# Four graph layers on one core: the wide RMS scale goes through DRAM instead of through TensorE

## Chip, cores and metric

One core of a Trainium2 chip runs the whole program. The metric is the device time of one execution in microseconds (us). The kernel before took 1296.66 us (median of three runs, 1295.83 to 1296.98).

## What is computed

128 graphs of 128 nodes with 128 features pass through four layers, each added to its input: `x = x + layer(relu(layernorm(x)), adj)`. The first is a convolution over the nodes, an affinity product and a gated unit, the second a gated neighbour sum with an ELU, the third a layer norm, a neighbour sum and two products. The change lies in the fourth:

```python
neighbor_sum = jnp.einsum('bnm,bmd->bnd', adjacency, x)
agg = epsilon * x + neighbor_sum
h = jnp.einsum('bnd,dh->bnh', agg, W1) + b1          # 128 -> 512
h = jax.nn.silu(_rmsnorm(h, rms_weight))             # h * rsqrt(mean(h*h) + 1e-6) * w
out = jnp.einsum('bnh,hd->bnd', h, W2) + b2          # 512 -> 128
```

The mean of squares needs one number for each node and graph. The kernel keeps `h` with the 512 hidden features on the partitions, in four chunks of 128, and the nodes along the free dimension. The scale `rsqrt(...)` of a node must therefore stand on every partition: a tile `rms_wide` of 128 partitions by 4 graphs by 128 nodes, the same row on each.

## The kernel before

Graphs go in 32 groups of four. Each elementwise instruction covers a tile of 128 by 512 (four graphs). The work of a group is cut into stages N (first norm), A1, A2 (layer one), B1 (layer two), B2 (layer three) and C (layer four), and the stages run shifted against each other: in turn t stage A1 works on group t-1, A2 on t-2, B1 on t-3, B2 on t-4 and C on t-5. There are 37 turns, counted from 0. Stage C runs in turns 5 to 36; all stages from A1 on are present in turns 5 to 32; A1 is missing in 33, A2 from 34, B1 in 35, B2 in 36.

There is no scheduler. Each engine has a function `turn` in which its instructions are written in a fixed order, and the engines are tied by semaphores alone. An instruction that waits holds up everything behind it on its engine.

The parts that the change touches, all of stage C:

- PE (TensorE). `split_product(..., "W1", ...)` makes hidden chunks 1, 0, 2 and 3 into banks 7, 6, 4 and 1, chunk 3 last (L555). Then come the transpose of h1n for B1 (L561), five taps of the convolution, the transpose of h2nn (L570), the last tap and the products `hom_het` of B1 (L581, L585). After these, four products of `square` with a column of ones (L592) give the sum of squares of each node into bank 1. Further on, after the products `se`, `W_t`, `hom` and six more for the gates and layer three, four products with the identity (L641) spread `rms_scale` over all partitions into bank 0. The last products of the turn are those with W2, which take `silu[0]` to `silu[3]` (L686 to L702). The matmuls stand in the profile on the lines of helpers: L372 `per_graph`, L378 `turned`, L384 to L386 the three parts of a split product.
- DVE (VectorE). In order, from the middle of the turn: `agg_lo` (L1028), the normalising of h1n, h0n, h2nn (L973), `c_hi` (L1060), `nmp_lo` (L1066), `h1_lo` (L1072, waits for h1 from ACT), `c_lo` (L1077), `message` (L1081), `conv_sum` (L1087), `f_hom` (L1095, L1096), `mean_square` (L1101), `conv_sum` again (L1107), `h_col_lo` (L1113), `left` (L1120), `gate_tanh` (L1126), `hom` (L1132, L1137), `mix` (L1142), `x_conv_lo` (L1149), `mix` (L1154), then the scaling of three hidden chunks by `rms_wide` (L1161), `elu_neg` (L1167) and the first two `silu` (L1172).
- POOL (GpSimd). `pair` (L1328), then `rms_scale = mean_square ** -0.5` (L1333, waits for `mean_square`), and behind it `x2_h2` (L1338), `adj_eps` (L1342), `x3_b2` (L1347) and `pair_lo` (L1352).
- ACT (ScalarE) copies bank 0 to `rms_wide` (L855). It also turns PE's transposed h1n into `h1` (L817, L818).
- SP issues all transfers: per turn one group of `x_in`, `adj` and `adj_rows`, and the store of `result`.

The variable names in the profile lose their numbers: `h_lo` is h0_lo, h1_lo by line, `x_h` is x2_h2, `x_b` is x3_b2, `perceptron` holds `square` and the hidden chunks.

Of the kernel before, what the change touches and what calls it, by code (L numbers as in the profile page):

```python
# [32 lines left out]
P = 128  # L33
GRAPHS = 128
PER = 4
# [80 lines left out]
def graph_layers(nc, d_x, d_adj, d_adj_rows, d_weights, d_split, d_columns, d_rows, d_out):  # L116
    with ExitStack() as ctx:
# [202 lines left out]
        rms_wide_done, rms_wide_ready = signal("rms_wide_done"), signal("rms_wide_ready")  # L320
# [7 lines left out]
        def _(sp):  # L328
# [6 lines left out]
            def turn(t):  # L335
# [18 lines left out]
                if t.C.real:  # L354
                    if t.C.past(0): sp.wait_ge(result_ready, t.C.upto())
                    sp.dma_start(d_out[:, t.C.at(), :, :],
                                 result[:, :, :]).then_inc(stored, 16)
# [6 lines left out]
        def _(pe):  # L364
# [91 lines left out]
            def turn(t):  # L456
# [89 lines left out]
                if g.real:  # L546
# [8 lines left out]
                    split_product(bank[1][:, :, :], "W1", 3 * P, agg_hi[:, :, :], agg_lo[:, :, :]).then_inc(hidden_done[3], 1)  # L555
                g = t.B1
# [29 lines left out]
                g = t.C  # L586
                if g.real:

                    pe.wait_ge(square_ready, g.upto())
                    pe.wait_ge(hidden_ready[3], g.upto())  # L590
                    for b in range(PER):
                        last = pe.matmul(bank[1][:, 0, b:b + 1], square[:, b, :], ones[:, 0:1],  # L592
                                         start=True, stop=True, skip_group_check=True)
                    last.then_inc(rms_done, 1)
                g = t.A1
                if g.real:
                    pe.wait_ge(h0_ready, g.upto())
                    pe.wait_ge(h0_lo_ready, g.upto())
                    if t.C.past(0): pe.wait_ge(hidden_ready[1], t.C.upto())
# [4 lines left out]
                if g.real:  # L604
# [6 lines left out]
                    if t.C.past(0): pe.wait_ge(mean_square_ready, t.C.upto())  # L611
# [16 lines left out]
                if g.real:  # L628
# [4 lines left out]
                    if t.C.past(0): pe.wait_ge(mean_square_ready, t.C.upto())  # L633
                    two_products(bank[1], h2_col_hi, h2_col_lo, rel_root_hi, rel_root_lo, 0)
                g = t.C
                if g.real:

                    pe.wait_ge(rms_scale_ready, g.upto())
                    if t.B1.past(0): pe.wait_ge(f_het_ready, t.B1.upto())
                    if g.past(1): pe.wait_ge(rms_wide_ready, g.upto(1))  # L640
                    per_graph(bank[0], lambda b: rms_scale[:, b:b + 1].to_broadcast([P, P]),  # L641
                              lambda b: identity[:, :]).then_inc(rms_wide_done, 1)
# [28 lines left out]
                if g.real:  # L671
# [3 lines left out]
                    if t.C.past(0): pe.wait_ge(rms_wide_ready, t.C.upto())  # L675
# [32 lines left out]
        def _(act):  # L708
# [15 lines left out]
            def turn(t):  # L724
# [126 lines left out]
                g = t.C  # L851
                if g.real:
                    act.wait_ge(rms_wide_done, g.upto())
                    if g.past(1): act.wait_ge(scaled_ready[CHUNKS - 1], g.upto(1))
                    act.activation(rms_wide[:, :, :], bank[0][:, :, :], ACT.Copy).then_inc(rms_wide_ready, 1)  # L855
# [68 lines left out]
        def _(dve):  # L924
# [59 lines left out]
            def turn(t):  # L984
# [67 lines left out]
                if g.real:  # L1052
                    if g.past(1): dve.wait_ge(h2_turned, g.upto(1))
                    normalise(norm2b, h2nn, h2, g)
                g = t.A1
# [41 lines left out]
                g = t.C  # L1097
                if g.real:
                    dve.wait_ge(rms_done, g.upto())
                    if g.past(1): dve.wait_ge(rms_scale_ready, g.upto(1))  # L1100
                    dve.tensor_scalar(mean_square[:, :], bank[1][:, 0, 0:PER], square_bias[:, :], HID * RMS_EPS,  # L1101
                                      ALU.add, ALU.max).then_inc(mean_square_ready, 1)
# [54 lines left out]
                if g.real:  # L1157
                    for c in range(3):
                        dve.wait_ge(rms_wide_ready, g.upto())
# [9 lines left out]
                if g.real:  # L1169
# [4 lines left out]
                    dve.wait_ge(rms_wide_ready, g.upto())  # L1174
# [80 lines left out]
        def _(pool):  # L1255
# [36 lines left out]
            def turn(t):  # L1292
# [118 lines left out]
```

## Times and profile before

| | |
|---|---|
| runs | 1296.66 us median (1295.83 to 1296.98) |
| profiled execution | 1296.33 us, of it 1294.5 us from the first to the last instruction |
| granted TensorE clock, mean | 0.983 |
| PE busy | 1226.0 us, 95% |
| DVE busy | 1145.1 us, 88% |
| ACT busy | 843.0 us, 65% |
| POOL busy | 616.4 us, 48% |
| DMA | 38.29 MB, mean 30 GB/s |

The span is the time between the first and the last instruction; the execution is 1.83 us longer. The busy shares are means over filling, 28 full turns and draining. Matmuls overlap, so the time between the starts of two of them says more than the length of one.

### The profile page before, as it was taken

What the parts mean: (1) busy time and instruction counts of PE and PEld (TensorE: products, weight loads), DVE (VectorE), ACT (ScalarE), POOL (GpSimd) and SP (SyncE); (2) the same over time, 40 slices, a digit from 0 to 9 for tenths busy, and PEclk for the clock granted to TensorE, in tenths of its full rate; (3) what the DMA queues carried; (4) which work ended last, traced back from release to release, by engine and by line L of the source; (5) the groups of instructions that cost most, each with busy time, mean ns of one, the idle gap of its engine ahead of it and who ended that gap; (6) DMA issues with size and microseconds to landing.
All of it is one profiled execution on the core that took longest, in us unless ns stands there. A gap on an engine that the chain in (4) does not pass through costs nothing.

```text
span 1294.5 us, 26946 instructions
## 1 busy us (share of the span) xinstructions
PE 1226.0 (95%) x8668; PEld 1129.9 (87%) x8668; DVE 1145.1 (88%) x3106; ACT 843.0 (65%) x1734; POOL 616.4 (48%) x686
## 2 busy tenths in 40 slices
PE   2999999999999999999999999999999999999665
PEld 2988999999999999999999999999999999998555
DVE  6588999999999999999999999999999999988763
ACT  1556667677676766777667676766767767676442
POOL 4344445544544455455445545544555454444421
PEclk9999999999999999999999999999999999999877
DMA  4010001111100011111001111100011100000000
GB/s 150 1 50 25 9 26 34 34 34 34 34 16 19 34 33 34 34 34 34 9 26 34 34 34 34 34 10 26 34 34 34 33 34 26 4 23 17 9 9 17
DMA packets 19289, 38.29 MB, mean 30 GB/s; under 512 B 2256, under 2 KB 2256, under 8 KB 19024
## 3 DMA queue, kind: packets, MB, share of 16 engines
q1 hardware_dynamic: 19152, 36.57, 8.4%
q8 instruction: 73, 1.20, 0.4%
q14 instruction: 64, 0.52, 0.1%
HBM read 28.18 MB, written 8.39 MB: 28 GB/s over the span
## 4 chain that ended last, share of the span: by engine, by line
PE 83%; DVE 9%; issue 5%; ACT 1%; DMA 1%; POOL 0%; DVEq 0%; SPq 0%; POOLq 0%; ACTq 0%
PE bank L372 23%; PE bank L384 18%; PE bank L385 17%; PE bank L386 17%; PE bank L378 4%; PE bank L592 2%; DVE perceptron L1161 2%; PE bank L667 1%; DVE hom L1137 1%; DVE h0n L973 1%; DVE silu L1172 1%; DMA rows<-in_rows_dram 1%; DVE hom L1132 1%; DVE norm_stats L961 1%; DVE mix L1154 1%
## 5 line engine op out<-in xcount | busy, mean ns | idle before, releaser
L1358 POOL TENSOR_TENSOR h_less_n<-h,candidate 128x512 f32<-128x512 f32 x32 | 41.1, 1286 | 329.6 <-ACT candidate L918 329.6
L384 PE MATMUL bank<-c_hi,weights_hi 128*128 128x256 f32 (+1 forms) x544 | 163.6, 301 | 0.0
L386 PE MATMUL bank<-c_hi,weights_lo 128*128 128x256 f32 (+1 forms) x544 | 156.5, 288 | 0.0
L385 PE MATMUL bank<-c_lo,weights_hi 128*128 128x256 f32 (+1 forms) x544 | 156.1, 287 | 0.0
L372 PEld LDWEIGHTS bank<-weights,silu 128*128 128x128 f32 x1024 | 127.5, 200 | 24.8 <-DVE silu L1172 22.2
L372 PE MATMUL bank<-weights,silu 128*128 128x128 f32 x1024 | 133.8, 287 | 9.1 <-DVE silu L1172 7.7
L1275 POOL TENSOR_TENSOR norm_scale<-norm_scale,minus_half 128x4 f32<-128x4 f32 x128 | 133.9, 1046 | 10.7
L1333 POOL TENSOR_TENSOR rms_scale<-mean_square,minus_half 128x4 f32<-128x4 f32 x32 | 33.3, 1041 | 216.7 <-DVE mean_square L1101 216.7
L384 PEld LDWEIGHTS bank<-c_hi,weights_hi 128*128 128x128 f32 x544 | 103.7, 191 | 0.4 <-issue 0.3
L385 PEld LDWEIGHTS bank<-c_lo,weights_hi 128*128 128x128 f32 x544 | 103.2, 190 | 0.1
L386 PEld LDWEIGHTS bank<-c_hi,weights_lo 128*128 128x128 f32 x544 | 103.1, 190 | 0.0
L855 ACT ACTIVATE rms_wide<-bank 128x512 f32<-128x512 f32 x32 | 19.2, 599 | 98.9 <-PE bank L372 98.9
L961 DVE BATCH_NORM_STATS2 norm_stats<-x 128x6 f32<-128x128 f32 x384 | 82.3, 275 | 1.2
L384 PE MATMUL bank<-pair_hi,pairs_hi 128*128 128x256 f32 x256 | 80.3, 314 | 0.0
L385 PE MATMUL bank<-pair_lo,pairs_hi 128*128 128x256 f32 x256 | 73.4, 287 | 0.0
L372 PEld LDWEIGHTS bank<-weights,h 128*128 128x128 f32 x512 | 67.8, 193 | 6.3
L386 PE MATMUL bank<-pair_hi,pairs_lo 128*128 128x256 f32 x256 | 73.2, 286 | 0.0
L384 PE MATMUL bank<-h_hi,weights_hi 128*128 128x512 f32 (+1 forms) x160 | 70.7, 442 | 2.0 <-DVE h_lo L1021 2.0
L967 DVE BATCH_NORM_AGGREGATE norm_moments<-norm_stats 128x2 f32<-128x6 f32 x512 | 49.0, 157 | 22.9 <-DVE norm_stats L961 21.9
L372 PE MATMUL bank<-weights,h 128*128 128x128 f32 x512 | 68.3, 277 | 0.0
L1161 DVE TENSOR_TENSOR perceptron<-perceptron,rms_wide 128x512 f32<-128x512 f32 x96 | 61.8, 695 | 5.7 <-ACT rms_wide L855 5.7
L386 PE MATMUL bank<-h_hi,weights_lo 128*128 128x512 f32 (+1 forms) x160 | 63.6, 398 | 0.0
(225 smaller groups left out, 4344.0 us busy)
## 6 DMA issues: line engine op xcount, KB each, us to landing
x_in<-in_x_dram SPq DMA_DIRECT2D x32, 256.0 KB, 2.7
adj<-in_adj_dram SPq DMA_DIRECT2D x32, 256.0 KB, 3.0
adj_rows<-in_adj_rows_dram SPq DMA_DIRECT2D x32, 256.0 KB, 3.7
out_dram<-result SPq DMA_DIRECT2D x32, 256.0 KB, 2.0
perceptron<-in_split_dram SPq DMA_DIRECT2D x1, 1088.0 KB, 10.2
perceptron<-in_split_dram SPq DMA_DIRECT2D x1, 944.0 KB, 5.2
weights<-in_weights_dram SPq DMA_DIRECT2D x1, 640.0 KB, 6.3
rows<-in_rows_dram SPq DMA_DIRECT2D x1, 256.0 KB, 7.9
```

Source lines behind the costliest of these rows:

```text
L372: last = pe.matmul(out[:, b, :], lhs(b), rhs(b), start=start and b == 0, stop=stop, skip_group_check=True)
L378: last = pe.transpose(out[:, b, :], tile[:, b, :], identity[:, :])
L384: pe.matmul(out, a_hi, hi, start=start, stop=False, skip_group_check=True)
L385: pe.matmul(out, a_hi, lo, start=False, stop=False, skip_group_check=True)
L386: return pe.matmul(out, a_lo, hi, start=False, stop=stop, skip_group_check=True)
L592: last = pe.matmul(bank[1][:, 0, b:b + 1], square[:, b, :], ones[:, 0:1], start=True, stop=True, skip_group_check=True)
L961: last = dve.bn_stats(norm.stats[:, b, :], tile[:, b, :])
L967: last = dve.bn_aggr(norm.moments[:, b, :], norm.stats[:, b, :])
L1161: dve.tensor_tensor(hidden[c][:, :, :], hidden[c][:, :, :], rms_wide[:, :, :], ALU.mult).then_inc(scaled_ready[c], 1)
L1275: pool.tensor_tensor(norm.scale[:, :], norm.scale[:, :], minus_half[:, :], ALU.pow).then_inc(norm.scale_steps, 1)
L1333: pool.tensor_tensor(rms_scale[:, :], mean_square[:, :], minus_half[:, :], ALU.pow).then_inc(rms_scale_ready, 1)
L1358: pool.tensor_tensor(h_less_n[:, :, :], h0[g % 2][:, :, :], candidate[:, :, :], ALU.subtract).then_inc(h_less_n_ready, 1)
```

## The change

Three things change. The sum of squares moves on PE to right behind hidden chunk 3 and writes bank 7 instead of bank 1; `mean_square` moves on DVE to right behind the normalising of h2nn. The four products with the identity and ACT's copy are gone. In their place SP stores `rms_scale` (128 nodes by 4) to a small DRAM tensor as four rows of 128, waits for the store, and loads that row of 512 to all 128 partitions of `rms_wide`. The wait that chunk 3 of bank 1 has been read moves to the product `hom`. POOL's order stays as it is.

```diff
 SP, stage C
+    sp.wait_ge(rms_scale_ready, t.C.upto())
+    if t.C.past(2): sp.wait_ge(rms_wide_loaded, t.C.transfers(1, 2))
+    sp.dma_start(d_scale[t.C % 2, :, :].rearrange("b n -> n b"),
+                 rms_scale[:, :]).then_inc(scale_stored, 16)
+    sp.wait_ge(scale_stored, t.C.transfers(1))
+    if t.C.past(1): sp.wait_ge(scaled_ready[CHUNKS - 1], t.C.upto(1))
+    sp.dma_start(rms_wide[:, :, :], d_scale[t.C % 2, :, :].partition_broadcast(P)).then_inc(rms_wide_loaded, 16)
     if t.C.past(0): sp.wait_ge(result_ready, t.C.upto())
 PE, behind hidden chunk 3 (was behind hom_het, into bank 1, with a wait for hidden_ready[3])
+    pe.wait_ge(hidden_ready[1], g.upto())
+    for b in range(PER):
+        last = pe.matmul(bank[7][:, 0, b:b + 1], square[:, b, :], ones[:, 0:1], ...)
+    last.then_inc(rms_done, 1)
 PE, ahead of the second half of rel
-    pe.wait_ge(rms_scale_ready, g.upto())
-    per_graph(bank[0], lambda b: rms_scale[:, b:b + 1].to_broadcast([P, P]),
-              lambda b: identity[:, :]).then_inc(rms_wide_done, 1)
 ACT
-    act.wait_ge(rms_wide_done, g.upto())
-    act.activation(rms_wide[:, :, :], bank[0][:, :, :], ACT.Copy).then_inc(rms_wide_ready, 1)
 DVE, behind normalise(norm2b, ...) (was behind f_hom)
+    dve.wait_ge(rms_done, g.upto())
+    dve.tensor_scalar(mean_square[:, :], bank[7][:, 0, 0:PER], square_bias[:, :], HID * RMS_EPS,
+                      ALU.add, ALU.max).then_inc(mean_square_ready, 1)
 DVE, scaling
-    dve.wait_ge(rms_wide_ready, g.upto())
+    dve.wait_ge(rms_wide_loaded, g.transfers(1))
 POOL, rms_scale
-    if g.past(1): pool.wait_ge(rms_wide_done, g.upto(1))
+    if g.past(1): pool.wait_ge(scale_stored, g.transfers(1, 1))
```

## Rows read from the trace of the kernel before

**Rows 1.** The page, part 4: the chain that ended last, by engine.

```profile
PE 83%; DVE 9%; issue 5%; ACT 1%; DMA 1%; POOL 0%; DVEq 0%; SPq 0%; POOLq 0%; ACTq 0%
```

**Rows 2.** The waits in total: us, times, longest us.

```profile
PEld bank L372 <- DVE silu L1172: 22.2, 32, 3.4
```

**Rows 3.** Timeline of PE, a full turn: start us, us, instructions, [idle before <-releaser].

```profile
635.04 1.16 PE L372 MATMUL bank<-weights,silu 128*128 128x128 f32 x8
...
656.39 0.60 PE L378 MATMUL bank<-identity,h1n 128*128 128x128 f32 x4
...
660.87 0.95 PE L592 MATMUL bank<-ones,perceptron 128*128 128x1 f32 x8
...
663.32 0.94 PE L372 MATMUL bank<-f_hom,adj 128*128 128x128 f32 x7
```

**Rows 4.** Timeline of PE, the product that spreads the scale and its follower.

```profile
629.56 1.05 PE L372 MATMUL bank<-identity,rms_scale 128*128 128x128 f32 x8
630.37 0.37 PE L384 MATMUL bank<-rel_root_hi,h_col_hi 128*128 128x256 f32 x1
```

**Rows 5.** Timeline of DVE, end of one turn and middle of the next.

```profile
627.70 1.09 DVE L1137 TENSOR_TENSOR hom<-hom,f_het 128x512 f32<-128x512 f32 x1
628.90 1.60 DVE L1142 SCALAR_TENSOR_TENSOR mix<-gate_tanh,hom 128x512 f32<-128x512 f32 x1
630.42 1.22 DVE L1149 TENSOR_TENSOR x_conv_lo<-conv_sum,x_conv_hi 128x512 fp32r<-128x512 f32 x1
...
632.17 1.88 DVE L1161 TENSOR_TENSOR perceptron<-perceptron,rms_wide 128x512 f32<-128x512 f32 x3
...
634.31 1.28 DVE L1172 SCALAR_TENSOR_TENSOR silu<-silu,perceptron 128x512 f32<-128x512 f32 x2
...
651.15 0.69 DVE L1028 TENSOR_TENSOR agg_lo<-bank,agg_hi 128x512 fp32r<-128x512 f32 x1 [0.88 <-ACT perceptron L778]
...
657.39 0.42 DVE L1060 CAST c_hi<-c 128x512 fp32r<-128x512 f32 x1
...
658.32 0.68 DVE L1072 TENSOR_TENSOR h_lo<-h,h_hi 128x512 fp32r<-128x512 f32 x1
...
661.07 0.42 DVE L1095 TENSOR_TENSOR f_hom<-bank,deg_scale 128x256 f32<-128x256 f32 x1 [0.20 <-PE bank L386]
```

**Rows 6.** Timeline of POOL over the same time.

```profile
624.72 1.02 POOL L1333 TENSOR_TENSOR rms_scale<-mean_square,minus_half 128x4 f32<-128x4 f32 x1 [6.59 <-DVE mean_square L1101]
625.71 1.28 POOL L1338 TENSOR_TENSOR x_h<-x,h 128x512 f32<-128x512 f32 x1
626.95 1.29 POOL L1342 TENSOR_TENSOR adj_eps<-adj,eps_identity 128x512 f32<-128x512 f32 x1
628.20 1.75 POOL L1347 TENSOR_TENSOR x_b<-x,rows 128x512 f32<-128x512 f32 x1
629.91 1.18 POOL L1352 TENSOR_TENSOR pair_lo<-pair,pair_hi 128x256 fp32r<-128x256 f32 x1
...
662.15 1.02 POOL L1333 TENSOR_TENSOR rms_scale<-mean_square,minus_half 128x4 f32<-128x4 f32 x1 [6.57 <-DVE mean_square L1101]
```

**Rows 7.** Timeline of ACT, the instruction that releases h1_lo.

```profile
657.65 0.60 ACT L818 ACTIVATE h<-bank 128x512 f32<-128x512 f32 x1
```

**Rows 8.** Timeline of DVE and of POOL, turn 35.

```profile
1255.60 3.44 DVE L1161 TENSOR_TENSOR perceptron<-perceptron,rms_wide 128x512 f32<-128x512 f32 x3 [2.74 <-ACT rms_wide L855]
...
1256.16 1.74 POOL L1347 TENSOR_TENSOR x_b<-x,rows 128x512 f32<-128x512 f32 x1
```

**Rows 9.** DMA issues: count, KB each, median us from issue to landing.

```profile
adj<-in_adj_dram SPq DMA_DIRECT2D x32, 256.0 KB, 3.0
...
out_dram<-result SPq DMA_DIRECT2D x32, 256.0 KB, 2.0
```

**Rows 10.** Timeline of all engines, the last turn (36).

```profile
1280.18 1.01 POOL L1333 TENSOR_TENSOR rms_scale<-mean_square,minus_half 128x4 f32<-128x4 f32 x1 [13.82 <-DVE mean_square L1101]
...
1283.06 1.90 DVE L1161 TENSOR_TENSOR perceptron<-perceptron,rms_wide 128x512 f32<-128x512 f32 x3 [2.96 <-ACT rms_wide L855]
```

More of the change, by code:

```diff
@@ L319, in graph_layers @@
         rms_done, mean_square_ready, rms_scale_ready = signal("rms_done"), signal("mean_square_ready"), signal("rms_scale_ready")
-        rms_wide_done, rms_wide_ready = signal("rms_wide_done"), signal("rms_wide_ready")
+        scale_stored, rms_wide_loaded = signal("scale_stored"), signal("rms_wide_loaded")
         scaled_ready, silu_tanh_ready, silu_ready = signals("scaled_ready", CHUNKS), signals("silu_tanh_ready", CHUNKS), signals("silu_ready", CHUNKS)
@@ L354, in turn @@
                 if t.C.real:
+                    sp.wait_ge(rms_scale_ready, t.C.upto())
+                    if t.C.past(2): sp.wait_ge(rms_wide_loaded, t.C.transfers(1, 2))
+                    with nc.allow_non_contiguous_dma(reason="one column per graph becomes a row"):
+                        sp.dma_start(d_scale[t.C % 2, :, :].rearrange("b n -> n b"),
[3 more added lines that the diff above has]
+                    sp.dma_start(rms_wide[:, :, :], d_scale[t.C % 2, :, :].partition_broadcast(P)).then_inc(rms_wide_loaded, 16)
                     if t.C.past(0): sp.wait_ge(result_ready, t.C.upto())
@@ L555, in turn @@
                     split_product(bank[1][:, :, :], "W1", 3 * P, agg_hi[:, :, :], agg_lo[:, :, :]).then_inc(hidden_done[3], 1)
+                    pe.wait_ge(hidden_ready[1], g.upto())
+                    for b in range(PER):
+                        last = pe.matmul(bank[7][:, 0, b:b + 1], square[:, b, :], ones[:, 0:1],
+                                         start=True, stop=True, skip_group_check=True)
+                    last.then_inc(rms_done, 1)
                 g = t.B1
@@ L585, in turn @@
                     two_products(bank[6], h1_hi, h1_lo, hom_het_hi, hom_het_lo, 2).then_inc(hom_het_done, 1)
[L586 to L594, printed above, removed]
                 g = t.A1
@@ L1054, in turn @@
                     normalise(norm2b, h2nn, h2, g)
+                g = t.C
+                if g.real:
+                    dve.wait_ge(rms_done, g.upto())
+                    if g.past(1): dve.wait_ge(rms_scale_ready, g.upto(1))
+                    dve.tensor_scalar(mean_square[:, :], bank[7][:, 0, 0:PER], square_bias[:, :], HID * RMS_EPS,
+                                      ALU.add, ALU.max).then_inc(mean_square_ready, 1)
                 g = t.A1
@@ L1096, in turn @@
                     dve.tensor_tensor(f_hom[:, 2:4, :], bank[6][:, 0:PER:2, :], scale[:, 2:4, :], ALU.mult).then_inc(f_hom_ready, 1)
[L1097 to L1102, printed above, removed]
                 g = t.A2
@@ L1173, in turn @@
                                                  in1=hidden[c][:, :, :], op0=ALU.add, op1=ALU.mult).then_inc(silu_ready[c], 1)
-                    dve.wait_ge(rms_wide_ready, g.upto())
+                    dve.wait_ge(rms_wide_loaded, g.transfers(1))
                     dve.wait_ge(hidden_ready[3], g.upto())
```

16 lines of the change are left out of this document (4 added, 12 removed).

## The prediction

> **What bounds the kernel now.** I read the page first, then the waits, then the timelines of PE, DVE, POOL and ACT over one full turn, and the draining last. In the chain that ended last PE has most and DVE nearly all of the rest [rows 1]; that suggests that any microsecond taken off PE is won. The waits correct this: in each of 32 turns PE's first product with W2 stood waiting for silu[0] from DVE [rows 2]. One full turn shows how tightly: DVE's two silu start at 634.31 and take 1.28, so the first ends near 634.99, and PE starts at 635.04 [rows 3, 5]. So the turn is a ring. PE gives agg; ACT and DVE take it (DVE's agg_lo starts at 651.15 after 0.88 us without work, so each turn DVE starts afresh from PE [rows 5]); from there DVE works almost without a gap up to silu[0], for which PE waits. The period is 662.15 - 624.72 = 37.43 us between two rms_scale [rows 6]. A shorter PE helps only if DVE's way from agg_lo to silu[0] becomes shorter too. I add 37.43 to the times of the earlier turn to put all on one clock, that of the turn with agg_lo at 651.15. The three scalings of DVE then start at 669.60 and silu[0] is ready near 672.42.
>
> **Part 1, the product with the identity is gone.** It held PE from 629.56 to 630.37, 0.81 us [rows 4], and its follower shows 0.37 where that shape otherwise takes about 0.29, some 0.08 more. PE: -0.89 us a turn. ACT's copy was no bound: ACT waited for this very product before it, and its next work is released by PE.
>
> **Part 2, sum of squares and mean_square earlier.** The same eight matmuls now stand at 656.39, where h1n was transposed, and everything on PE from there to the old place moves 0.79 us later. The first effect: h1 on ACT ends at 657.65 + 0.60 = 658.25 before [rows 7] and let h1_lo start at 658.32 [rows 5]. PE's transpose ended at 656.39 + 0.60 = 656.99 [rows 3], 657.78 now, and ACT's two passes of about 0.5 and 0.6 follow, so h1_lo is released at 658.92, 0.60 later. mean_square itself costs DVE no wait: the sums end at 656.39 + 0.95 = 657.34, DVE is free at 657.39 [rows 3, 5]. It ends near 657.62, rms_scale follows on POOL from 657.70 to 658.7 with the 1.02 of before [rows 6].
>
> **Part 3, what is queued behind rms_scale.** This decides. POOL sat idle 6.57 us for mean_square [rows 6]; behind it stand x2_h2, adj_eps, x3_b2 and pair_lo, four passes that need nothing else. They ran from 625.71 to 631.09. In that stretch DVE instructions with two SBUF inputs were held: L1137 started at 627.70, POOL's adj_eps ended at 628.24, L1137 at 628.79; L1142 waited for x3_b2 (629.95) and ended 630.50; L1149 waited for pair_lo (631.09) and ended 631.64 [rows 5, 6]. Each ends 0.55 after POOL. An unhindered one takes 0.68, so the three lost 0.42, 0.92 and 0.55: 1.89 us. Instructions that read PSUM in the same stretch were not held.
>
> The Trainium skill, SBUF — State Buffer, section "SBUF: two separate sides", calls this an exclusive lock of the port pair that VectorE and GpSimd share, held for a whole instruction, and only against VectorE instructions with two SBUF inputs or in a two-port mode; the rows agree in all three cases (0.55 us from POOL's end to DVE's), and sharing by bandwidth would have made all of them equally slow.
>
> Now the four passes start at 658.7, four microseconds sooner. Then DVE is at h1_lo and c_lo, both with two SBUF inputs. Does POOL get in between two DVE instructions that stand back to back? Turn 35 says yes: three scalings took 3.44 instead of 1.88, the second having been held until x3_b2 ended at 1257.90 [rows 8], and L1149 was held right behind L1142 [rows 5]. By this pattern: x2_h2 runs 658.7 to 659.97; h1_lo, issued at 658.92, ends 660.52 (held 0.92). adj_eps, pending, runs until 1.16 later (as x3_b2 did behind L1137: 628.79 to 629.95), 661.68; c_lo ends 662.23 (held 1.11). x3_b2 and pair_lo run until 664.1, when DVE reads PSUM only; h_col_lo comes at 664.5, free.
>
> The sum for DVE from agg_lo to the scalings, per full turn:
> - h1_lo released later: +0.60; held: +0.92; c_lo held: +1.11;
> - the 0.20 that f_hom waited for PE, with 0.08 of overlap, is covered: -0.28;
> - mean_square and the short wait before it are gone behind f_hom: -0.24;
> - the wait of L1132 for PE's hom is covered: -0.17;
> - L1137, L1142, L1149 no longer held: -1.89.
>
> Together +0.05 us. PE's own gain goes in the same place: f_hom is ready at about 664.17, while PE took it up at 663.32 [rows 3]; the product hom starts 0.85 later, and this takes back the 0.89 of part 1. PE reaches the W2 products at about 672.3 and still waits for silu[0] at 672.5. 28 full turns: +1.4 us. Both ends for this term: if h1_lo takes the ports before x2_h2 (it misses them by 0.2 us), only c_lo is held and a turn changes by -0.2 to -0.7, depending on whether h_col_lo then meets x3_b2 or pair_lo; if neither were held, DVE would gain 1.98 and PE bounds at about -1.0 (0.89 and the small wait for silu[0]). Upward, should h_col_lo be held too, +0.6. I take +0.05, since the order of the starts at POOL and DVE comes straight from the rows.
>
> **Part 4, the way through DRAM.** No row has a store of 4-byte pieces. The nearest are a store of 256 KB, landing in 2.0 us, and a load of 256 KB, in 3.0 [rows 9]. I take 2.5 and 3.0 and 0.2 for SP's two reactions: 5.7 us, bounds 4.5 and 9 (three times the store). In full turns it ends at 658.7 + 5.7 = 664.4 and is needed at 669.6: hidden behind DVE's work, with 5 us to spare. SP stands idle there anyway, with its loads of the turn issued before and its store of result due only in the next. If that cover went, each microsecond above 10.9 would cost 28 us.
>
> The Trainium skill, DMA: Bandwidth & Descriptors, "Rules for kernel authors", says that a strided last dimension becomes one descriptor per element, here 512 of them, and advises against it; its "Anatomy of one DMA" puts some 2 us of fixed cost on each transfer. An estimate from that page, 2 us and a little for the store, stays hidden all the same; no row shows such a store.
>
> **Part 5, draining.** Turns 33 and 34 have no c_lo, so only h1_lo is held, while the later DVE instructions are freed of 1.9 us or more; PE's hom comes 0.7 later: -1.2 each. In turn 35 the way is exposed: rms_scale can start about 1.0 sooner and DVE's contention of 1.56 (3.44 - 1.88) [rows 8] goes, but 5.7 takes the place of product and copy: +0.9. In turn 36 rms_scale ended at 1281.2 and the scalings began at 1283.06 [rows 10]. It ends near 1280.2 now, because chunk 3 need not be read first; 5.7 later is 1285.9: +2.9. Draining: +1.4, bounds -1 and +8. Filling up to turn 5 has no stage C and doesn't change.
>
> **Sum.** Profiled execution 1296.33 (1294.5 of span and 1.83 around it) + 1.4 + 1.4 = 1299.1 us. The runs' median is 0.3 above the profiled execution, which is left aside: 1299.
>
> **Rivals.**
> - A, the gain comes through: POOL's passes and h1_lo, c_lo miss each other, wholly or in part. For it: 0.2 us decide who goes first. Against: rows 5, 6 and 8. It gives -0.2 to -0.7 a turn in part (1278 to 1292), -1.0 in full: 1296.33 - 28 + 1.4 = 1270. Chance 0.20 in part, 0.10 in full.
> - B, slower because the scale arrives late: the place is DVE's first scaling, where it waits for rms_wide_loaded. Its price is twice the excess in turns 35 and 36 from the first microsecond above 5.7, and 28 times the excess from 10.9 on. At 9 us: +6.6, 1306. For it: 512 separate pieces. Against: bytes are few (2 KB). Chance 0.13.
> - My forecast, gain and collision cancel, 1295 to 1304: 0.57.
>
> **How the numbers follow.** A measurement of this kernel tells 0.2% (2.6 us) from no change. A is faster: 0.30. Of my own case 0.32 lies within 0.2% of 1296.66 and 0.25 above; with B, slower is 0.38. The range of 8 in 10 takes in the partial half of A and B up to its 9 us: 1278 to 1306. The likeliest case alone has 1295 to 1304.
>
> **What would show it.** DVE's h1_lo and c_lo longer than 1.2 us each, L1137, L1142 and L1149 back at 0.7; x2_h2 starting right before h1_lo; PE still waiting for silu[0] in each turn and now also for f_hom; the period near 37.5; rms_wide landing 5 us before its use in full turns and late in 35 and 36. h1_lo at 0.68 with a period near 36.5 would show A; a wait of the first scaling for the DMA in full turns would show B.

## Result: 1450.99 us, 11% slower; the scale comes late in every turn

The kernel after took 1450.99 us (median of four runs, 1436.93 to 1460.22), the kernel before 1296.82 beside it: a ratio of 1.111, 95% interval 1.106 to 1.115. The ratio compares fast runs with fast runs, 1436.93 and 1443.41 us of the kernel after (granted clock 0.948 and 0.942) without its two slow ones of 1458.58 and 1460.22 (0.935 and 0.933). The profile is that of the run of 1443.41. The forecast was 1299, its range 1278 to 1306. The time lies far outside, on the side of rival B.

The page of the kernel after, its span, granted clock by slices, parts 4, 5 and 6. The columns are those of the page of before.

```profile
span 1441.6 us, 26401 instructions
...
PEclk9999999999999999999999999999999999998755
...
PE 36%; DMA 30%; issue 13%; DVE 13%; POOL 5%; ACT 2%; POOLq 0%; DVEq 0%; SPq 0%; ACTq 0%
...
L1151 DVE TENSOR_TENSOR perceptron<-perceptron,rms_wide 128x512 f32<-128x512 f32 x96 | 60.6, 686 | 114.5 <-DMA rms_wide<-scale_dram 114.5
...
rms_wide<-scale_dram SPq DMA_DIRECT2D x32, 256.0 KB, 4.9
```

In the chain PE has fallen from 83% to 36%, and DMA has 30% where it had 1% [rows 1]. Part 5 names the place: the first scaling of DVE waited 114.5 us for the load. Part 6 shows the load, but no landing time for the store of the scale. It has to be read from SP, which issues the load as soon as the store has landed.

Timeline of the kernel after, one full turn with `agg_lo` at 707.03: SP, then DVE, POOL and PE (start us, us, instructions, [idle before <-releaser]).

```profile
714.71 0.38 SPq L358 DMA_DIRECT2D scale_dram<-rms_scale  x1
725.16 0.33 SPq L362 DMA_DIRECT2D rms_wide<-scale_dram  x1
...
707.03 0.69 DVE L1018 TENSOR_TENSOR agg_lo<-bank,agg_hi 128x512 fp32r<-128x512 f32 x1 [0.87 <-ACT perceptron L773]
714.85 1.63 DVE L1068 TENSOR_TENSOR h_lo<-h,h_hi 128x512 fp32r<-128x512 f32 x1 [0.45 <-ACT h L813]
716.41 1.77 DVE L1073 TENSOR_TENSOR c_lo<-c,c_hi 128x512 fp32r<-128x512 f32 x1
722.99 0.69 DVE L1127 TENSOR_TENSOR hom<-hom,f_het 128x512 f32<-128x512 f32 x1
723.79 0.69 DVE L1132 SCALAR_TENSOR_TENSOR mix<-gate_tanh,hom 128x512 f32<-128x512 f32 x1
724.40 0.68 DVE L1139 TENSOR_TENSOR x_conv_lo<-conv_sum,x_conv_hi 128x512 fp32r<-128x512 f32 x1
728.38 1.89 DVE L1151 TENSOR_TENSOR perceptron<-perceptron,rms_wide 128x512 f32<-128x512 f32 x3 [2.70 <-DMA rms_wide<-scale_dram]
...
713.55 1.13 POOL L1323 TENSOR_TENSOR rms_scale<-mean_square,minus_half 128x4 f32<-128x4 f32 x1 [2.09 <-DVE mean_square L1049]
714.66 1.28 POOL L1328 TENSOR_TENSOR x_h<-x,h 128x512 f32<-128x512 f32 x1
...
731.27 2.08 PE L380 MATMUL bank<-weights,silu 128*128 128x128 f32 x8 [2.77 <-DVE silu L1162]
```

The store is issued at 714.71 and has landed by 725.16, 10.45 us later; over the 32 turns it is 8.49 to 10.97, with a median of 8.73. The load takes from 725.16 to 728.38, 3.2; its median is 4.9. DVE had finished its other work at 725.68 and stood 2.70, and PE stood 2.77 for silu[0]. Over all full turns the way from `agg_lo` to the first scaling took 21.1 to 22.2 us, where it had been 18.45.

The two transfers are not two separate prices here. In 23 of the 32 turns the store took 8.5 to 9.1 and the first scaling began 4.6 to 5.5 behind the load's issue; in the other 9, the turn above among them, it was 10.0 to 11.0 and 3.0 to 4.5. Together they are 13.4 to 14.5 in every turn. SP in a turn of the first kind (`agg_lo` at 788.94), then windows of that turn and of the one above, with the columns us, PE busy (instructions), granted clock, DMA share, GB/s:

```profile
796.62 0.38 SPq L358 DMA_DIRECT2D scale_dram<-rms_scale  x1
805.37 0.33 SPq L362 DMA_DIRECT2D rms_wide<-scale_dram  x1
...
798.20:808.30 10.10, 9.69 (x61) 1.00 0.00 0
808.30:810.10 1.80, 1.80 (x14) 1.00 0.37 146
716.30:726.40 10.10, 9.69 (x61) 1.00 0.01 2
726.40:728.20 1.80, 1.80 (x14) 1.00 0.37 146
```

The load was issued 8.75 behind the store in one turn and 10.45 in the other, yet its 256 KB moved from 11.7 behind the store's issue in both. So here it is the store, from its issue on, that sets when the row has been loaded, and of what part 6 calls the load's time the first 1.2 or 3 us passed before its data moved (0.9 in g2_apart64, below).

What PE does after its stand costs more. Windows of PE in the kernel after, with the same columns. The first three follow the stand above, the last two the stand of the next turn.

```profile
728.00:731.00 3.00, 0.50 (x3) 0.95 0.00 0
731.00:734.00 3.00, 2.73 (x11) 0.50 0.00 0
734.00:737.00 3.00, 3.00 (x23) 0.98 0.02 5
770.00:773.00 3.00, 0.38 (x2) 1.00 0.00 0
773.00:776.00 3.00, 3.00 (x22) 1.00 0.02 5
```

Behind the first stand TensorE had 0.50 of its clock, that is 1.2 instead of 2.4 GHz, and got 11 matmuls done in 3 us where it got 22 behind the second. Those two turns, in which PE stood 2.77 and 2.62 for silu[0], lasted 41.69 and 40.22 us. Of the 27 periods between full turns 9 lie between 40.1 and 40.7, the other 18 between 41.6 and 43.4. So the 147.1 us between the spans (1441.6 - 1294.5) split in this way. The longer way to the scalings: some 2.95 in each of 28 full turns (83), 4.2 and 4.8 in turns 33 and 34, 11.2 and 11.9 in turns 35 and 36, 115 in all. The rest is 32. It fits the slower clock after stands: from PE's first product with W2 to the next `agg_lo` the 9 short periods took 16.1, as all 27 did before, and the 18 others 17.4 to 19.0, some 33 us more in all. The length of the stand does not tell the two kinds apart: it was 2.45 to 3.09 in the short ones and 2.54 to 4.14 in the others.

### The profile page after: what moved, and what is told of

The parts are those of the page before. It is cut to its first block, busy times and chain, and to the rows that moved or that the text cites. A ratio compares the mean times of both kernels' runs of the same rounds, so it can differ in the third digit from the quotient of the medians.

```text
span 1441.6 us, 26401 instructions
## 1 busy us (share of the span) xinstructions
PE 1256.6 (87%) x8412; PEld 1138.4 (79%) x8412; DVE 1144.9 (79%) x3106; ACT 828.8 (57%) x1702; POOL 619.6 (43%) x686
## 2 busy tenths in 40 slices
DMA packets 40792, 46.73 MB, mean 32 GB/s; under 512 B 19664, under 2 KB 19664, under 8 KB 40528
## 4 chain that ended last, share of the span: by engine, by line
PE 36%; DMA 30%; issue 13%; DVE 13%; POOL 5%; ACT 2%; POOLq 0%; DVEq 0%; SPq 0%; ACTq 0%
DMA scale_dram<-rms_scale 20%; PE bank L380 13%; DMA rms_wide<-scale_dram 10%; PE bank L392 7%; PE bank L393 7%; PE bank L394 7%; DVE perceptron L1151 3%; POOL rms_scale L1323 2%; PE bank L386 2%; DVE norm2b_stats L951 2%; DVE silu L1162 2%; DVE agg_lo L1018 1%; POOL pair L1318 1%; ACT perceptron L773 1%; DVE norm2b_moments L957 1%
## 5 line engine op out<-in xcount | busy, mean ns | idle before, releaser
L380 PE MATMUL bank<-weights,silu 128*128 128x128 f32 x1024 | 154.8, 315 | 116.5 <-DVE silu L1162 116.5
L380 PEld LDWEIGHTS bank<-weights,silu 128*128 128x128 f32 x1024 | 147.7, 226 | 133.2 <-DVE silu L1162 129.7
L1151 DVE TENSOR_TENSOR perceptron<-perceptron,rms_wide 128x512 f32<-128x512 f32 x96 | 60.6, 686 | 114.5 <-DMA rms_wide<-scale_dram 114.5
L867 ACT ACTIVATE silu<-perceptron,half_rms 128x512 f32<-128x512 f32 x64 | 42.7, 714 | 106.7 <-DVE perceptron L1151 106.7
L726 ACT ACTIVATE odd_conv<-bank,bn_scale 128x264 f32<-128x264 f32 x32 | 15.4, 481 | 97.5 <-PE bank L394 97.5
```

The costliest lines, as they stand in the source:

```text
L380: last = pe.matmul(out[:, b, :], lhs(b), rhs(b), start=start and b == 0, stop=stop, skip_group_check=True)
L867: act.activation(silu[c][:, :, :], hidden[c][:, :, :], ACT.Tanh, scale=half_rms[:, c:c + 1]).then_inc(silu_tanh_ready[c], 1)
L1151: dve.tensor_tensor(hidden[c][:, :, :], hidden[c][:, :, :], rms_wide[:, :, :], ALU.mult).then_inc(scaled_ready[c], 1)
```

## The experiments

Each ratio is against runs of the kernel before on the same chip. Where it says one run, the time is that of a single run and has no interval. "Period" is the time from one `agg_lo` to the next in a full turn, "way" that from `agg_lo` to the first scaling; before they were 37.43 and 18.45.

| kernel | time, us | ratio (95%) | store, us | load, us | period | way |
|---|---|---|---|---|---|---|
| after | 1450.99 | 1.111 (1.106 to 1.115) | 8.5 to 11.0, 8.73 | 4.9 | 41.65, mean | 21.1 to 22.2 |
| e1_early_sum | 1324.81 | 1.021 (1.019 to 1.023) | none | none | 38.46 | 18.65 |
| e2_no_dram | 1296.26 | 0.999 (0.998 to 1.000) | none | none | 37.57 | 18.58 |
| e3_load_only | 1301.24 | 1.003 (1.002 to 1.005) | once | 3.1 | 37.58 | 18.58 |
| e4_pieces16 | 1301.82 | 1.004 (1.002 to 1.005) | 1.4 to 2.6, 1.41 | 3.9 | 37.58 | 18.58 |
| g1_one_column | 1410.72 | one run | 7.2 to 10.1, 7.68 | 4.9 | 38.7 to 41.6, first two 52 | 19.7 to 21.0 |
| g2_apart64 | 1301.04 | one run | 1.8 to 2.6, 1.99 | 3.2 | 37.57 | 18.58 |
| j2_apart16 | 1307.45 | one run | 2.2 to 3.4, 2.84 | 3.1 | 37.58 | 18.57 |
| j1_columns | 1346.71 | one run | 7.1 to 9.1, 7.46 | 4.1 | 38.1 to 39.0 | 19.1 to 20.0 |
| g3_gate | 1279.62 | 0.986 (0.985 to 0.988) | none | none | 37.10 | 18.11 |
| g4_view_gate | 1325.12 | 1.022 (1.020 to 1.024) | 1.4 to 2.9, 1.41 | 4.1 | 38.30 | 18.10 |
| k2_act_turn_gate | 1288.09 | 0.994 (0.992 to 0.995) | 1.4 to 3.0, 1.41 | 4.1 | 37.07 | 18.09 |
| k1_act_turn_gate_move | 1273.42 | 0.982 (0.980 to 0.983) | 1.4 to 3.0, 1.41 | 4.1 | 36.52 | 17.09 |

"Store" is the time from its issue to the issue of the load, which waits for it, shortest and longest of 32 turns and their median (in j1 from the first of four issues); "load" is the median from issue to landing. Single turns that differ are left out of "period" and "way", above all turn 23 (see rival A below).

### The change in parts: e1, e2, e3

e1_early_sum: the sums and `mean_square` at their new places, the transfers taken out, product and copy put back.

```diff
 (in words, against the kernel after)
-    SP: store of rms_scale, load of rms_wide
+    PE, ahead of the second half of rel: per_graph(bank[0], rms_scale spread, identity)
+    ACT: act.activation(rms_wide[:, :, :], bank[0][:, :, :], ACT.Copy)
```

> The kernel before with one part of the change alone: the sum of squares (PE) and mean_square (DVE) stand at their new, early places; the product with the identity and ACT's copy to rms_wide stay, nothing goes through DRAM. My theory (collision): h1_lo 1.6 and c_lo 1.8 us long, L1137, L1142 and L1149 of before back at 0.68, the way of DVE from agg_lo to the scalings 18.5 to 18.6 us (18.45 before). f_hom comes 0.85 us late for PE and PE still has the product, so PE reaches the products with W2 some 0.75 us later than before: a period near 38.2 instead of 37.43, about 1316 us. Rival (an early sum is harmless): 37.4 a turn, 1297 us, and then the whole loss of the changed kernel lies in the transfers.

e2_no_dram: the whole change without its transfers.

```diff
-    SP: store of rms_scale, load of rms_wide (in words)
-    dve.wait_ge(rms_wide_loaded, g.transfers(1))
+    dve.memset(rms_wide[:, :, :], 0.05)
```

> The changed kernel without the way through DRAM: rms_wide is filled once with a constant, so both transfers and the wait of the scalings for them are gone and the scale is not applied; sums, mean_square and rms_scale are still computed at their places. My theory: what is left is my forecast for the full turns, gain on PE and collision cancel, a period of 37.5 to 37.6 us; with nothing exposed in draining 1290 to 1298 us. Rival (PE's 0.89 us come through once the transfers are gone): a period near 36.5 and 1265 to 1275 us. If it stays above 1400 us, the transfers aren't the cause at all.

e3_load_only: the store only in the first turn of stage C, the load in each.

```diff
+    if t.C.first:
         sp.dma_start(d_scale[0, :, :].rearrange("b n -> n b"), rms_scale[:, :]).then_inc(scale_stored, 16)
+        sp.wait_ge(scale_stored, 16)
```

> The changed kernel with the store in the first of its turns only; the load to all partitions is issued in each turn as soon as rms_scale is ready, so it reads the row of the first group and the scale is not that of the group. Theory (the store of 512 pieces of 4 bytes is the term that was mis-sized): the load alone takes 3 to 5 us from 7.7 us after agg_lo, is landed 13 us after it and hidden by 5 us in full turns; the period falls to 37.5 to 37.6, the clock stays up, 1298 to 1308 us with draining. Rival (the load of one row by 128 partitions, or traffic of the queue, makes it late): still a wait of DVE for the transfer in full turns and over 1350 us.

e2 took 1296.26, as long as before, and e3 5 us more, though it loads 256 KB in each turn. So the 147 us between the spans of after and before hang on the store, or on store and load in a row. e1 has neither transfer and is 27 us slower than the runs beside it (1297.45): moving the sums costs by itself, and taking the product out only pays that back. Its period was expected at 38.2 and came at 38.46, since the wait of `hom_het` told below had been left out. The difference between e1 and e2 is 38.46 - 37.57 = 0.89 a turn, the value of part 1.

Timeline of DVE, POOL and PE in e2_no_dram, a full turn with `agg_lo` at 726.65.

```profile
734.50 1.62 DVE L1061 TENSOR_TENSOR h_lo<-h,h_hi 128x512 fp32r<-128x512 f32 x1 [0.46 <-ACT h L805]
736.04 1.78 DVE L1066 TENSOR_TENSOR c_lo<-c,c_hi 128x512 fp32r<-128x512 f32 x1
744.03 0.69 DVE L1132 TENSOR_TENSOR x_conv_lo<-conv_sum,x_conv_hi 128x512 fp32r<-128x512 f32 x1
...
734.29 1.27 POOL L1318 TENSOR_TENSOR x_h<-x,h 128x512 f32<-128x512 f32 x1
735.53 1.74 POOL L1322 TENSOR_TENSOR adj_eps<-adj,eps_identity 128x512 f32<-128x512 f32 x1
...
735.70 0.28 PE L386 MATMUL bank<-pair_hi,pairs_lo 128*128 128x256 f32 x1
736.22 0.36 PE L384 MATMUL bank<-hom_het_hi,h_hi 128*128 128x256 f32 x1 [0.24 <-issue]
...
738.52 1.13 PE L372 MATMUL bank<-weights,h 128*128 128x128 f32 x8
739.79 0.94 PE L372 MATMUL bank<-f_hom,adj 128*128 128x128 f32 x6
```

Here the collision of part 3 is bare. x2_h2 gets in 0.21 before h1_lo, h1_lo ends at 736.12, adj_eps has begun by then and c_lo ends only at 737.82, x3_b2 follows; `x_conv_lo` is back at 0.69. What the forecast had not priced is what PE does with a late h1_lo. Its products `hom_het` of layer three take h1_lo: before, the first of them came 0.12 behind `pairs_lo` (659.33 to 659.45 in its timeline), here 736.22 - 735.70 = 0.52. The product `hom` comes 1.27 behind `W_t`, where it was 0.89 before (663.32 [rows 3] behind 662.43). Summed over the turn by starts, PE lost product and follower (-0.91), gained these two waits (+0.41, +0.38) and 0.26 in small pieces: +0.14, which is the period's 37.57 - 37.43. In e1 the 0.91 is not lost, and 37.43 + 1.05 = 38.48 is about its period (38.46 measured).

e1 also shows what PE's small stand ahead of the products with W2 is worth. PE and DVE in the kernel before, then in e1_early_sum (`agg_lo` at 702.05).

```profile
634.61 0.39 PE L386 MATMUL bank<-nmp_hi,weights_lo 128*128 128x512 f32 x1
```

```profile
724.05 0.39 PE L386 MATMUL bank<-nmp_hi,weights_lo 128*128 128x512 f32 x1
724.45 1.13 PE L372 MATMUL bank<-weights,silu 128*128 128x128 f32 x8
...
723.20 1.30 DVE L1168 SCALAR_TENSOR_TENSOR silu<-silu,perceptron 128x512 f32<-128x512 f32 x2 [0.25 <-ACT silu L873]
```

In e1 silu[0] is ready near 723.9, before the product ahead has even started, and still the first product with W2 comes 0.40 behind that one. Before it came 0.43 behind (634.61 to 635.04 [rows 3]). So of the stand that looked like a wait for silu[0] only some 0.03 was one. PE and DVE arrived there together, and in e1 it is PE that sets the period: the way of DVE grew by 0.20, the period by 1.03.

### The store: e4, g1, g2, j1, j2

e4_pieces16: the same bytes laid graph innermost in DRAM, so that a node's four scales are one piece of 16 bytes.

```diff
-    sp.dma_start(d_scale[t.C % 2, :, :].rearrange("b n -> n b"),
+    sp.dma_start(d_scale[t.C % 2, :, :].rearrange("b n -> (b n)").rearrange("(n b) -> n b", b=PER),
```

> The changed kernel with the store written as 128 pieces of 16 bytes, partition by partition, instead of 512 of 4 bytes; the same 2 KB, the numbers land in another order and the scale is not that of the node. Theory (the store costs by the piece): 8.6 us from issue to the load's issue, less some 2 us that are fixed, over 32 pieces an engine gives 0.2 us a piece; 8 pieces then take 3.6 us, the pair lands 8.5 us after the issue and is hidden: a period of 37.5 to 37.6, no wait for the DMA in full turns, 1300 to 1310 us. Rival (the cost is the round trip to DRAM and the semaphore, whatever the pieces): 8 to 10 us stay and the time stays near 1440 us.

The store took 1.4 us, less than half of the 3.6 that a price by the piece had given.

g1_one_column: in each turn only one graph's column is stored, 128 pieces of 4 bytes side by side.

```diff
-    sp.dma_start(d_scale[t.C % 2, :, :].rearrange("b n -> n b"), rms_scale[:, :])
+    sp.dma_start(d_scale[t.C % 2, 0:1, :].rearrange("b n -> n b"), rms_scale[:, 0:1])
```

> The changed kernel with one column of rms_scale stored in each turn (128 pieces of 4 bytes, 512 bytes in all); the other three rows are stored in the first two turns only, so the scale of three graphs is that of earlier ones. Known: 512 pieces of 4 bytes land in 8.3 to 10.5 us, 128 pieces of 16 bytes in 1.4 us. Theory (the number of pieces decides, little else): as for 128 pieces of 16 bytes, 1.4 to 2 us. Rival (pieces under 16 bytes are slow in themselves, 8 of them an engine at 0.2 to 0.3 us): 2.5 to 4 us. In both cases it is hidden in full turns, period 37.6, about 1302 us; told apart by the time to landing.

Neither of the two came: the store took 7.7 us. Its first two turns also hold a whole store ahead of the small one and last 52 us each, so some 26 us of its 1410.72 are not the experiment's.

g2_apart64: 512 pieces as in the change, each 64 bytes from the next in DRAM.

```diff
-    "scale_dram", (2, PER, P)
+    "scale_dram", (2, PER, P, 16)
-    sp.dma_start(d_scale[t.C % 2, :, :].rearrange("b n -> n b"),
+    sp.dma_start(d_scale[t.C % 2, :, :, 0].rearrange("b n -> n b"),
-    sp.dma_start(rms_wide[:, :, :], d_scale[t.C % 2, :, :].partition_broadcast(P))
+    sp.dma_start(rms_wide[:, :, :], d_rows[0:PER, :].partition_broadcast(P))
```

> The changed kernel with the 512 pieces of 4 bytes stored 64 bytes apart in DRAM instead of side by side; the load takes four rows of the weights' tensor instead, as long as the right row, so the scale is not applied. Theory (number of pieces): the store still lands in 8 to 10.5 us, period 40 or more. Rival (neighbouring pieces from several engines fall into one line of DRAM and wait for each other): 2 to 4 us, period 37.6. A second question: the load took 3.1 us where nothing had just been stored and 3.9 to 4.9 behind a store; if the cause is reading what was just written, it takes 3.1 here.

j1_columns: four transfers of one column each, piece by piece interleaved, so that four neighbouring partitions write into one stretch of 64 bytes.

```diff
+    for b in range(PER):
-    sp.dma_start(d_scale[t.C % 2, :, :].rearrange("b n -> n b"), rms_scale[:, :])
+        sp.dma_start(<n b view of e4>[:, b:b + 1], rms_scale[:, b:b + 1])
```

> The changed kernel with the 512 pieces of 4 bytes stored by four transfers, one for each column of rms_scale, piece n of column b at place 4n + b: every 64 bytes of DRAM again get 16 pieces of 4 bytes, but all from four neighbouring partitions (as in the 16-byte case, which was fast) instead of from sixteen; the scale lands in another order and is not that of the node. Known: side by side by graph 8.3 to 10.5 us, 64 bytes apart 2.0 us. Theory L (many small writes to one stretch of 64 bytes wait for each other, whoever makes them): 7 us or more from the last issue to the load's issue, scalings late, period over 39. Theory M (it is the meeting of pieces from distant partitions, thus of different transfer engines): 2 to 3 us after the last of four issues, hidden, period 37.6.

j2_apart16: as g2, with 16 bytes from one piece to the next (`(2, PER, P, 4)`).

> As g2_apart64 (constant rows loaded in place of the scale, which is not applied), with the 512 pieces of 4 bytes 16 bytes apart: a stretch of 64 bytes gets 4 pieces instead of 1 or 16. Theory L (time goes with the number of writes that fall into one stretch): between 2.0 and 8.6 us, 3 to 4. Theory M (different engines in one stretch): 2.0 us as at 64 bytes, since four neighbouring partitions share a stretch as in the 16-byte case. Either way hidden, period 37.6, about 1301 us.

SP's waits in total (us, times, longest us) for the store: kernel after, then g1_one_column.

```profile
SPq L362 <- DMA scale_dram<-rms_scale: 268.4, 31, 10.5
```

```profile
SPq L368 <- DMA scale_dram<-rms_scale: 240.0, 32, 9.6
```

The same row of j1_columns, j2_apart16, g2_apart64 and e4_pieces16, in this order.

```profile
SPq L363 <- DMA scale_dram<-rms_scale: 186.8, 32, 7.1
```

```profile
SPq L362 <- DMA scale_dram<-rms_scale: 76.7, 32, 3.0
```

```profile
SPq L362 <- DMA scale_dram<-rms_scale: 50.3, 32, 2.1
```

```profile
SPq L362 <- DMA scale_dram<-rms_scale: 39.2, 32, 2.1
```

The mean wait was 8.7 us in after, 7.5 in g1, 5.8 in j1 (behind issues that took 1.75 themselves), 2.4 in j2, 1.6 in g2 and 1.2 in e4. Three readings of the store fall by this. It is not the number of pieces in the main: g2 has the same 512 and waits 1.6, g1 has a quarter of them and waits 7.5 (1.2 less than after, so the number has a small share). It is not the bytes, which are 2 KB in after and 0.5 KB in g1. It is not how many partitions meet in one stretch of 64 bytes: in j1 they are 4 as in j2 and e4, where after has 16, and j1 stays slow, though less so. What parts the slow three from the quick three is how many separate writes fall into one stretch of 64 bytes: 16 in after, g1 and j1, 4 in j2 and e4, 1 in g2. Any longer stretch would part them in the same way, so the 64 bytes are only my yardstick. Among the quick three e4 (four pieces of 16 bytes) waits less than g2, but store and load together come to 5.3 in e4, 5.2 in g2 and 5.9 in j2, so whether the piece's size counts by itself stays open. j1 and j2 were to tell theory L (crowding) from theory M (distant partitions meeting): j1 waited 5.8, where L had 7 or more and M 2 to 3, and j2's store took 2.84, where L had 3 to 4 and M 2.0; both are nearer to L. g1, g2, j1 and j2 are single runs, but each has 32 stores, and those of the slow and the quick kernels don't overlap. What in the chip makes crowded writes slow is not shown.

The Trainium skill, DMA: Bandwidth & Descriptors, section "Specifications", says that transfers below 512 bytes are done by reading, changing and writing back. Pieces that share a stretch and must be changed one after the other would fit the order of these rows; but g2's pieces are just as small, and its store took 2.0 us. No run here shows such a step.

The load's own time differs too: 3.1 to 3.2 us in e3, g2 and j2, which load what was not just written, 3.9 in e4 and 4.9 in after. That fresh writes slow it is not shown, and in after they can't be all of it: in 9 turns the load of a row just as fresh took 3.0 to 4.5, when it was issued 10 us or more behind the store. Its 4.9 is in part the tail of the slow store.

### POOL's passes: g3, and two that aim to be faster: g4, k2, k1

g3_gate: e2, and POOL's x2_h2 waits until DVE has done c_lo.

```diff
+    if t.A1.past(0): pool.wait_ge(c1_lo_ready, t.A1.upto())
     pool.tensor_tensor(x2_h2, ...)
```

> The kernel e2_no_dram (no transfers, constant scale) with one wait more: POOL's x2_h2 waits for DVE's c_lo, so that POOL's four passes start when DVE goes on to instructions that read PSUM. In e2 PE stood 0.39 us ahead of hom_het (for h1_lo) and 0.38 us ahead of hom (for f_hom) in each full turn, period 37.57. Theory (collision at the shared ports): h1_lo and c_lo go back to 0.68, both waits of PE go, h_col_lo may be held by x3_b2 instead; period 36.8 (37.57 - 0.77), 1296 - 22 = 1274 us. Rival (DVE or ACT bound the ring anyway): PE's wait for silu[0] grows by what the others lose, period 37.3 to 37.6, over 1289 us.

Lines of DVE in g3_gate (busy, mean ns of one, idle before).

```profile
L1096 DVE TENSOR_TENSOR h_col_lo<-rel,h_col_hi 128x512 fp32r<-128x512 f32 x32 | 53.2, 1663 | 1.8 <-ACT rel L812 1.8
L1061 DVE TENSOR_TENSOR h_lo<-h,h_hi 128x512 fp32r<-128x512 f32 x32 | 23.7, 741 | 14.8 <-ACT h L805 14.8
L1066 DVE TENSOR_TENSOR c_lo<-c,c_hi 128x512 fp32r<-128x512 f32 x32 | 22.3, 697 | 0.0
```

h1_lo and c_lo are back at 0.7, so it was POOL that held them, and the period fell by 0.47 to 37.10. I had expected 36.8: the passes now meet `h_col_lo` (1.66 where e2 had 0.68), and PE's next product comes some 0.46 late for `gate_tanh` behind it.

g4_view_gate: e4's store and g3's gate with all of the computation done. The load brings rows with the graph innermost, and DVE reads them with a step of 16 bytes.

```diff
+    rms_view = rms_wide[:, :, :].rearrange("p n b -> p b n")
-    dve: hidden[c][:, :, :], rms_wide[:, :, :], ALU.mult
+    dve: hidden[c][:, :, :], rms_view, ALU.mult
```

> A version meant to be right and fast: the store in 128 pieces of 16 bytes (node by node, four graphs side by side), the broadcast load as it is, and DVE's four scalings read rms_wide with the nodes 16 bytes apart; POOL's x2_h2 waits for c_lo as in g3_gate. Theory: as g3 in full turns (36.8 us) plus the exposed transfers in the last three turns, known from e4 (1301.8 against 1296.3): 1279 us, faster than both. Rival (reading 16 bytes apart slows DVE's scalings): the four take more than 0.68 each; at 1.3 each the ring grows by up to 1.9 us a turn, 1330 us.

One row of part 5 decides, where the same instruction had 695 ns before (61.8 us for 96).

```profile
L1152 DVE TENSOR_TENSOR perceptron<-perceptron,rms_wide 128x512 f32<-128x512 f32 x96 | 99.1, 1092 | 10.6 <-DMA rms_wide<-scale_dram 10.6
```

The step costs 0.4 us in each scaling, three of them on the way to silu[0]; the period rose by 1.2 over g3's and the gain was gone. 1279 us had been expected; it is the rival's 1330 that came near.

k2_act_turn_gate: the load goes into a tile of its own, and ACT, which has time, copies it into the order that DVE wants. k1_act_turn_gate_move: k2, and DVE's h_col_lo moves from behind `conv_sum` to behind the first pass of `hom`, out of reach of POOL's passes.

```diff
 k2
+    act.wait_ge(rms_stage_loaded, g.transfers(1))
+    act.activation(rms_wide[:, :, :], rms_stage[:, :, :].rearrange("p n b -> p b n"), ACT.Copy)
 k1, DVE
-    dve.tensor_tensor(h2_col_lo, h2_col, h2_col_hi, ALU.subtract)    # behind conv_sum
     dve.tensor_tensor(hom, bank[1], scale, ALU.mult)
+    dve.tensor_tensor(h2_col_lo, h2_col, h2_col_hi, ALU.subtract)    # here
```

> As k1_act_turn_gate_move with h_col_lo at its place of before. Theory: period 37.1 as in g3_gate, 1279.6 + 5.5 = 1285 us. The difference to k1 is the price of h_col_lo held by POOL: 12 us.

> A version meant to be right and faster than both: store in 128 pieces of 16 bytes (1.4 us), broadcast load to a tile with the four graphs side by side, and ACT, at the place of its old copy, turns it to rms_wide by graph, so that DVE's scalings read it dense; POOL's x2_h2 waits for c_lo; DVE's h_col_lo stands behind its product hom (L1132 of before) instead of ahead of left. In g3_gate h_col_lo was held 1.1 us by POOL and PE stood 0.46 us for gate_tanh. Theory: that wait goes too, ACT's 0.6 us falls into its idle time, period 36.65; 1279.6 (g3) - 0.45 x 28 + 5.5 for exposed transfers = 1272 us. Rival (ACT's strided copy is slow or in the way of rel and the tanh): over 1285.

Timeline of SP, ACT and DVE in k1_act_turn_gate_move, a full turn with `agg_lo` at 707.57.

```profile
715.25 0.33 SPq L360 DMA_DIRECT2D scale_dram<-rms_scale  x1
717.89 0.33 SPq L364 DMA_DIRECT2D rms_stage<-scale_dram  x1
721.45 0.68 DVE L1129 TENSOR_TENSOR h_col_lo<-rel,h_col_hi 128x512 fp32r<-128x512 f32 x1
721.49 1.13 ACT L853 ACTIVATE rms_wide<-rms_stage 128x512 f32<-128x512 f32 x1
724.66 1.89 DVE L1159 TENSOR_TENSOR perceptron<-perceptron,rms_wide 128x512 f32<-128x512 f32 x3
```

The scale stands ready at 722.62, 2.0 before its use; nothing of the way through DRAM shows in a full turn. It does in turns 35 and 36, whose ways are 3.3 and 5.1 us longer than before. h1_lo and c_lo take 0.7 and h_col_lo 0.68 (it took 1.77 in k2), and the move was worth 0.55 a turn, 14.7 us (12 had been expected). k1 is 1.8% faster than before, with every part of the computation in it. Most of that is not the change's: the gate and the move of h_col_lo give POOL's passes a place where they hold nobody. The kernel before with such a move alone was not run, so what the DRAM way adds to it stays open.

## Why the prediction was wrong, point by point

**The bound of the kernel now, half right.** The ring holds in the kernel after: what lengthened DVE's way from `agg_lo` to the scalings by 2.9 us lengthened the turn by the same, with the clock's share on top. But PE's stand in 32 turns [rows 2] was read as a wait for silu[0], and only some 0.03 of it was (e1, above). DVE's way was not the one bound; PE's own path was as long, and where that grew, in e1, the period grew with it.

**Part 1, right.** -0.89 a turn was forecast, and e1 against e2 has 0.89.

**Part 2, right in its starts.** h1_lo was to be released 0.60 later: `agg_lo` to h1_lo was 7.17 before [rows 5] and is 7.82 after. `mean_square` shows no cost to DVE in the rows.

**Part 3, right for DVE, by another road for PE.** h1_lo was to take 1.60 and took 1.63; c_lo, issued when h1_lo was done, was to end 1.71 behind it and ended 1.70 behind it (718.18 behind 716.48); L1127, L1132 and L1139 are at 0.69, 0.69 and 0.68. The way to the scalings was to grow by 0.05 and grew by 0.13 in e2. The step to PE was right in its outcome, a period of 37.5 (37.57 measured), though by another road: the late `hom` cost 0.38 instead of 0.85, and the wait of `hom_het` for h1_lo, 0.41, had been left out. The two and some small pieces come to 1.05, which takes back the 0.89 and a little more. e2, which is the forecast without its DRAM part, took 1296.26.

**Part 4, the step that failed, by its store.** The sum had 2.5 for the store, 3.0 for the load and 0.2: 5.7, with bounds 4.5 and 9. Measured were 8.73 and 4.9 in the median, some 13.6 together and 13.4 to 14.5 in every turn: more than twice the price, and half as much again as the upper bound. Where 5 us to spare had been forecast, 2.7 were missing, and the load stood exposed in every full turn. Nor are the two independent terms, as the sum had them: the load's data waited for 11.7 us behind the store's issue, whenever the load was issued. The cause lies in how the price was chosen: the nearest row was a store of 256 KB in few large pieces [rows 9], and I took its time because the bytes were fewer. For writes of 4 bytes that row says nothing, and the bound "three times the store" was made from the same row. The spread that the price had in truth, by the experiments, is 1.4 to 11.0 us for the same 2 KB. The estimate of 2 us and a little, from the fixed cost in the Trainium skill, DMA: Bandwidth & Descriptors, "Anatomy of one DMA", fits g2's store (1.99) and misses this one (8.73), and the measurement decides; that section fits its figure to transfers issued by GpSimd, and here SP issues them. The 512 separate pieces are there: part 2 of the profile of after counts 19664 packets under 512 bytes where before has 2256, 544 more a turn.

**Rival B had the mechanism and its price, but not its size.** Its place (DVE's first scaling), its threshold of 10.9 and its factor of 28 are what came: 28 x (13.6 - 10.9) = 76. Measured were 83 over before, of which 28 x 0.13 = 4 are e2's; the cover was as set, from the store's issue at 7.68 behind `agg_lo` to 18.58, 10.90. Turns 35 and 36 by its rule: the forecast's 3.8 and twice 13.6 - 5.7, 20 together; 23 were measured. It got 0.13 and was worked out only at 9 us, below its own threshold, so that 28 times an unknown entered the range as 6.6 us.

**The clock, not in the sum.** The prices of a late scale were worked out at full clock. After the stand PE ran at half of it in one of the two turns shown, and the periods say the same of 18 in 27. The 32 us that the longer way leaves over fit this, but no run held the clock up with the scale late, so the share is worked out and not isolated.

**Part 5** is swallowed by the same term: turns 33 and 34 were to win 1.2 each and lost 4.2 and 4.8, since there too the load came last. In e2, without it, their way is 16.0 in turn 33 where before had 17.2, so the 1.2 is there; in turn 34 it is 17.75 where before had 17.65, so that one was not to be had.

**Rival A** came in one full turn of 28. x2_h2 got in 0.2 ahead of h1_lo in all of e2's full turns and in all but one of after's. In turn 23 POOL was 0.3 later and h1_lo went first, in after and in seven of the other kernels. Turn 23 of e4_pieces16, DVE and POOL (`agg_lo` at 804.83):

```profile
812.65 0.69 DVE L1068 TENSOR_TENSOR h_lo<-h,h_hi 128x512 fp32r<-128x512 f32 x1
813.26 1.78 DVE L1073 TENSOR_TENSOR c_lo<-c,c_hi 128x512 fp32r<-128x512 f32 x1
...
812.77 1.71 POOL L1328 TENSOR_TENSOR x_h<-x,h 128x512 f32<-128x512 f32 x1
```

Only c_lo was held, and the period was 36.65, 0.78 below before: a little more than the 0.2 to 0.7 that A had for this case. So the 0.2 us that decide who goes first were as narrow as the prediction said. g3 shows what a full escape of h1_lo and c_lo is worth, 0.33 a turn against before (0.47 against e2), where 1.0 had been set; the passes find another instruction to hold.

## To carry to other kernels

A transfer's price is not in its bytes and not in its number of pieces alone: writes of 4 bytes packed side by side in DRAM took 8.5 to 11 us for 2 KB, the same 2 KB in pieces of 16 bytes 1.4 to 3. A load that follows such a store is priced with it, from the store's issue, and not as a term of its own. Where a column must become a row, let each partition write its values as one piece, and turn the order on an engine that has time. And when a term has no row and stands behind a threshold with a factor of the number of turns, work out both sides of the threshold, however unlikely the far one looks; then ask of each pass that moves on POOL which two-input instruction of DVE it will meet at its new place.

## What the hardware showed that was not expected

- Stores of 4-byte pieces, issue to landing: 512 side by side 8.5 to 11.0 us, 128 side by side 7.2 to 10.1, 512 at a distance of 16 bytes 2.2 to 3.4, at 64 bytes 1.8 to 2.6; 128 pieces of 16 bytes side by side 1.4 to 3.0.
- Loading 2 KB to all partitions (256 KB) took 3.1 us where the source was not just written, 3.9 and 4.9 (medians) right behind the stores of e4 and after. In after its data moved 11.7 us behind the store's issue, whether the load was issued 8.75 or 10.45 behind it.
- A 128x512 product on DVE took 1.09 us with one input read at a step of 16 bytes, 0.68 without; ACT's copy of that shape 1.13 at that step, 0.60 without (the copy from PSUM of before).
- TensorE at 1.2 GHz for about 3 us after a stand of 2.77 us in one turn and not in the next, after 2.62. In g1_one_column the same followed a stand of 1.80 us (granted clock 0.50 from 770 to 773 us).
- A pass of POOL that was ready got in between h1_lo and c_lo, which stand back to back on DVE: c_lo took 1.77 us where it took 0.68 before and 0.69 in g3.
